# Merging the two key halves of a windowed attention's scores ahead of the softmax, and parting them on GpSimd behind it

### What is the reference?

```python
N_HEADS, WINDOW = 16, 32        # head width 8, 16 windows in a sequence
Kw, Vw = win(Kb), win(Vb)       # a window's keys: the 32 of the window before it, then its own 32
scores = einsum('bhncd,bhnkd->bhnck', Qb, Kw) / sqrt(Dh)
qi = arange(32)[:, None]
kk = arange(64)[None, :]
band = (kk > qi) & (kk <= qi + 32)
mask = where((arange(N) == 0)[:, None, None], band & (kk >= 32), band)
scores = where(mask, scores, -inf)
p = softmax(scores, axis=-1)
o = einsum('bhnck,bhnkd->bhncd', p, Vw)
...
x = x + g * (o @ W_O + b_O) + (1 - g) * (states @ C_w)   # states: a linear recurrence over time
```

### What does the change do?

The mask's product is gone from TensorE, and each scores product starts its bank by itself. VectorE copies, by a predicate, the earlier half's score over the own half's where the key's place is behind the query (for the first window of a sequence: a large negative number); the maximum, the subtraction, the exponential and the transpose then work on 32 keys a head in place of 64. GpSimd multiplies each transposed block by two 0/1 masks and so writes the two halves that `pv` reads, unchanged in form. The sums over keys read the merged block, with half the products, and stand earlier in TensorE's order: the first half one chunk sooner, the second ahead of the last chunk's `pv`. Buffers are laid out anew (`wdrive`, `xrT`, `rowf`, `hh` and `tcmp` share other tiles), and two setup copies on GpSimd are gone and one fill is new.

```diff
-    q, k = p[:, None] % W, np.arange(2 * W)[None, :]
-    band = (k > q) & (k <= q + W)
-    c[:, C_MASK:C_MASK + 2 * W] = np.where(band & (k >= W), 0.0, NEG)
-    c[:, C_MASK + 2 * W:C_MASK + 4 * W] = np.where(band, 0.0, NEG)
+    a, w = p[:, None] % W, np.arange(W)[None, :]
+    c[:, C_MASK:C_MASK + W] = w > a
+    c[:, C_MASK + W:C_MASK + 2 * W] = a > w
+    c[:, C_MASK + 2 * W:C_MASK + 3 * W] = a <= w
...
-            pool.tensor_copy(identb[:, :], ident).then_inc(pool_setup, 1)
-            pool.tensor_copy(maskb[:, :], const[:, C_MASK:C_MASK + 4 * W]).then_inc(pool_setup, 1)
...
+            pool.memset(neg[:, :], NEG).then_inc(pool_const, 1)
...
+            def split(b, c):
+                pool.wait_ge(dve_pT, NCH * b + c + 3)
+                if c == 0:
+                    pool.wait_ge(pe_pv, b + 1)
+                    if b == 0:
+                        pool.wait_ge(pe_place, 1)
+                k = slice(2 * c, 2 * c + 2)
+                pool.tensor_tensor(pT[:, k, :, :, :].rearrange("p a g s q -> p (a g) s q"),
+                                   pS[:, k, :, :].rearrange("p a g q -> p (a g) q").unsqueeze(2).to_broadcast(
+                                       [P, 2 * HG, 2, W]),
+                                   const[:, C_MASK + W:C_MASK + 3 * W].rearrange("p (s q) -> p s q", s=2).unsqueeze(1
+                                       ).to_broadcast([P, 2 * HG, 2, W]), ALU.mult).then_inc(pool_pT, 1)
...
             def attend(b, beside):
                 for n in range(4):
                     beside(n)
+                for c in range(NCH):
+                    split(b, c)
                 if b:
                     add_y(b)
...
             def sums(out, h):
 
                 q, k = slice(h * SEQ // 2, (h + 1) * SEQ // 2), slice(h * NBLK // 2, (h + 1) * NBLK // 2)
-                for s in range(2):
-                    for g in range(HG):
-                        last = mm(out[g * W:(g + 1) * W, q], const[:, C_BLK:C_BLK + W], pT[:, k, g, s, :],
-                                  start=(s == 0), stop=(s == 1), skip_group_check=True)
+                for g in range(HG):
+                    last = mm(out[g * W:(g + 1) * W, q], const[:, C_BLK:C_BLK + W], pS[:, k, g, :],
+                              start=True, stop=True)
                 last.then_inc(pe_den, 1)
...
                         pe.wait_ge(dve_sub, NCH * b + c + 1)
-                        m0 = maskb[:, 0:4 * W].rearrange("p (a k) -> p a k", a=2).unsqueeze(2).to_broadcast([P, 2, HG, 2 * W]) \
-                            if c == 0 else maskb[:, 2 * W:4 * W].unsqueeze(1).to_broadcast([P, 2 * HG, 2 * W])
-                        mm(S[c % 2][:, :], identb[:, :], m0, start=True, stop=False, skip_group_check=True)
                         for k in range(2):
                             j = 2 * c + k
                             for m in range(4):
                                 last = mm(S[c % 2][m * W:(m + 1) * W, k * 256:(k + 1) * 256],
                                           qT[:, j * W:(j + 1) * W], kx[:, m, :, j * W:(j + 2) * W],
-                                          start=False, stop=(k == 1), skip_group_check=True)
+                                          start=True, stop=True)
                         last.then_inc(pe_scores, 1)
...
                         n = c - 3
-                        pe.wait_ge(dve_pT, NCH * b + n + 3)
+                        if n == NCH - 1:
+                            pe.wait_ge(act_gate, b + 1)
+                            pe.wait_ge(dve_pT, NCH * b + NCH + 2)
+                            sums(GB, 1)
+                        pe.wait_ge(pool_pT, NCH * b + n + 1)
                         if n:
                             pv(2 * n - 1, False)
                         last = pv(2 * n, n == 0)
-                        if n == NCH - 3:
+                        if n == NCH - 4:
                             pe.wait_ge(act_drive, b + 1)
                             sums(GC, 0)
                 last = pv(NBLK - 1, False)
                 last.then_inc(pe_pv, 1)
-                pe.wait_ge(act_gate, b + 1)
-                sums(GB, 1)
...
                         s3 = S[c % 2][:, :].rearrange("p (u k) -> p u k", u=8)
+                        own = s3[:, :, W:2 * W]
+                        behind = const[:, C_MASK:C_MASK + W].bitcast(I32).unsqueeze(1)
                         v.wait_ge(pe_scores, NCH * b + NCH + c + 1)
-                        v.tensor_reduce(smax[:, c % 2, :], s3, AX_X, ALU.max).then_inc(dve_max, 1)
+                        if c == 0:
+                            v.copy_predicated(own[:, 0:HG, :], behind.to_broadcast([P, HG, W]),
+                                              neg[:, :].unsqueeze(1).to_broadcast([P, HG, W]))
+                            v.copy_predicated(own[:, HG:8, :], behind.to_broadcast([P, HG, W]),
+                                              s3[:, HG:8, 0:W]).then_inc(dve_merge, 1)
+                        else:
+                            v.copy_predicated(own, behind.to_broadcast([P, 8, W]), s3[:, :, 0:W]).then_inc(dve_merge, 1)
+                        v.wait_ge(dve_merge, NCH * b + c + 1)
+                        v.tensor_reduce(smax[:, c % 2, :], own, AX_X, ALU.max).then_inc(dve_max, 1)
                         v.wait_ge(dve_max, NCH * b + c + 1)
 
                         if c >= 2:
                             v.wait_ge(act_exp, NCH * b + c - 1)
-                        tt(sc[:, c % 2, :].rearrange("p (u k) -> p u k", u=8), s3,
-                           smax[:, c % 2, :].unsqueeze(2).to_broadcast([P, 8, 2 * W]), ALU.subtract
+                        tt(sc[:, c % 2, :].rearrange("p (u k) -> p u k", u=8), own,
+                           smax[:, c % 2, :].unsqueeze(2).to_broadcast([P, 8, W]), ALU.subtract
                            ).then_inc(dve_sub, 1)
                     if c >= 1:
                         i = c - 1
                         v.wait_ge(act_exp, NCH * b + i + 1)
-                        v.transpose(pT[:, 2 * i:2 * i + 2, :, :, :].rearrange("p a g s q -> p (a g s q)"),
+                        v.transpose(pS[:, 2 * i:2 * i + 2, :, :].rearrange("p a g q -> p (a g q)"),
                                     pr[:, i % 2, :]).then_inc(dve_pT, 1)
```

More of the change, by code:

```diff
@@ L39 @@
 C_MASK = C_BLK + W
-C_RESET = C_MASK + 4 * W
+C_RESET = C_MASK + 3 * W
 C_IE = C_RESET + E * T
@@ L143, in program @@
         ow = sb("ow", [P, D])
-        wdrive = sb("wdrive", [P, D])
+        wdrive = bw
         wv = sb("wv", [P, D])
-        identb = sb("identb", [P, P], BF16)
-        maskb = sb("maskb", [P, 4 * W], BF16)
+        neg = sb("neg", [P, W])
         ones = sb("ones", [P, P])
@@ L173, in program @@
         oid = sb("oid", [P, NT], I32)
-        tcmp = sb("tcmp", [1, NT, E])
         texpf = sb("texpf", [1, 2, NT])
@@ L188, in program @@
         smax = sb("smax", [P, 2, 8])
-        sc = sb("sc", [P, 2, 512])
-        pr = sb("pr", [P, 2, 512])
-        xrT = pr
+        sc = sb("sc", [P, 2, 8 * W])
+        pS = sb("pS", [P, NBLK, HG, W])
+        pr = sb("pr", [P, 2, 8 * W])
         pT = sb("pT", [P, NBLK, HG, 2, W])
@@ L201, in program @@
         ln2 = sb("ln2", [P, 8, TB])
-        hh = sb("hh", [P, SEQ])
+        hh = oT
         hT = sb("hT", [P, SEQ])
@@ L208, in program @@
         inblk = onehot[:, K * T * P:K * T * (P + NT)].rearrange("p (n s) -> p n s", s=NT)
-        rowf = sc[0:RP, 0, 0:R_N]
+        xrT = mix[:, 0:2, :]
+        rowf = mix[0:RP, 2, 0:R_N]
         ET = E * T
@@ L219, in program @@
         logitq = vT[:, :]
+        tcmp = early[0:1, 13 * ET:13 * ET + NT * E].rearrange("p (t e) -> p t e", e=E)
         cmpj = early[:, 11 * ET:11 * ET + E * MB].rearrange("p (e j) -> p e j", e=E)
@@ L291, in program @@
         dve_sub, dve_pT, dve_rden, dve_oT = sem("dve_sub"), sem("dve_pT"), sem("dve_rden"), sem("dve_oT")
+        dve_merge, pool_pT = sem("dve_merge"), sem("pool_pT")
         dve_attn, dve_h, dve_acc = sem("dve_attn"), sem("dve_h"), sem("dve_acc")
@@ L414, in _ @@
             pool.memset(ones[:, :], 1.0).then_inc(pool_const, 1)
+            pool.memset(neg[:, :], NEG).then_inc(pool_const, 1)
             pool.memset(kx[:, :, :, 0:W], 0.0).then_inc(pool_const, 1)
-            pool.wait_ge(pool_const, 3)
+            pool.wait_ge(pool_const, 4)
             pool.wait_ge(w_in, 64)
@@ L432, in _ @@
                                ).then_inc(pool_setup, 1)
+            pool.wait_ge(pool_setup, 4)
+            pool.tensor_copy(rowp[:, :], rowf).then_inc(pool_setup, 1)
+            pool.wait_ge(pool_setup, 5)
+            pool.tensor_tensor(rowf, rowf, rowp[:, :], ALU.subtract).then_inc(pool_setup, 1)
             pool.wait_ge(pool_setup, 6)
-            pool.tensor_copy(rowp[:, :], rowf).then_inc(pool_setup, 1)
+            pool.tensor_copy(rowp[QR:2 * QR, :], rowf[QR:2 * QR]).then_inc(pool_setup, 1)
             pool.wait_ge(pool_setup, 7)
-            pool.tensor_tensor(rowf, rowf, rowp[:, :], ALU.subtract).then_inc(pool_setup, 1)
```

(14 more changed lines are left out.)

### Where does the old version spend its time?

One profiled execution on the slowest core, in us unless ns is written; L12 is line 12 of the kernel. 1 busy time (PEld: TensorE's weight loads), 2 busy tenths in 40 slices (PEclk: granted clock), 3 DMA queues, 4 the chain that ended last, 5 costly groups with the idle time before them and its releaser, 6 DMA issues.

```text
span 287.8 us, 6195 instructions
## 1 busy us (share of the span) xinstructions
PE 210.0 (73%) x2247; PEld 153.7 (53%) x2247; DVE 203.8 (71%) x544; ACT 150.5 (52%) x351; POOL 113.4 (39%) x112
## 2 busy tenths in 40 slices
PE   0047502088969999896999998979999979677800
PEld 0032301085539988553879783546997835336600
DVE  3895899605998715999852179998224399985994
ACT  1057630165359788734674795355577933538300
POOL 1450000865005777720565766035642430241550
PEclk9997975559999999999999999999999999999955
DMA  6736000876003998830156877004666009100004
GB/s 198 191 112 181 0 1 2 295 281 191 5 2 95 278 298 317 229 105 0 39 176 201 224 217 257 7 3 126 183 197 191 27 21 267 30 1 2 0 0 146
DMA packets 23024, 36.68 MB, mean 127 GB/s; under 512 B 2833, under 2 KB 16402, under 8 KB 22994
## 3 DMA queue, kind: packets, MB, share of 16 engines
q1 hardware_dynamic: 20498, 31.17, 35.1%
q0 software_dynamic: 2496, 5.12, 6.3%
HBM read 30.58 MB, written 5.70 MB: 126 GB/s over the span
## 4 chain that ended last, share of the span: by engine, by line
DVE 42%; PE 37%; issue 10%; DMA 5%; ACT 3%; POOL 2%; SPq 0%; DVEq 0%; POOLq 0%
PE S L882 10%; PE EO L893 10%; DVE smax L1087 7%; DVE sc L1092 6%; DVE pT L1098 5%; DVE rden L1103 5%; DMA xg<-token_rows,gid 3%; PE OV L865 2%; DVE pT L1017 2%; PE GA L858 2%; DMA x<-in_x 2%; DVE pT L1020 2%; PE GB L858 2%; DVE xhat L962 1%; DVE comb L1199 1%
## 5 line engine op out<-in xcount | busy, mean ns | idle before, releaser
L478 POOL DMA_INDIRECT xg<-token_rows,gid x39 | 42.4, 1088 | 65.2 <-DVE gid L1033 31.5
L485 POOL DMA_INDIRECT expert_rows<-eo,oid x39 | 42.7, 1095 | 33.8 <-DVE eo L1163 29.2
L646 ACT ACTIVATE heT<-S,pk 128x128 f32<-128x128 f32 x156 | 44.8, 375 | 9.7 <-PE S L882 9.2
L1163 DVE TENSOR_TENSOR eo<-EO,pk 128x128 f32<-128x128 f32 x39 | 11.3, 289 | 52.6 <-PE EO L893 48.0
L882 PE MATMUL S<-xeT,pk 128*128 128x128 f32 x312 | 44.0, 287 | 0.0
L893 PE MATMUL EO<-pk,heT 128*128 128x128 f32 x312 | 42.4, 279 | 0.6 <-DVE eo L1163 0.6
L613 ACT ACTIVATE pr<-sc 128x512 f32<-128x512 f32 x32 | 20.2, 630 | 42.4 <-DVE sc L1092 42.4
L882 PEld LDWEIGHTS S<-xeT,pk 128*128 128x128 f32 x312 | 40.6, 203 | 1.6 <-issue 1.4
L893 PEld LDWEIGHTS EO<-pk,heT 128*128 128x128 f32 x312 | 38.8, 195 | 1.1 <-ACT heT L646 0.6
L656 ACT ACTIVATE xeT<-XT,pk 128x128 f32<-128x128 f32 x39 | 18.1, 463 | 31.0 <-PE XT L874 30.7
L794 PE MATMUL S<-kx,qT 128*32 128x256 f32 x512 | 34.3, 385 | 0.0
(11 more groups left out here) (186 smaller groups left out, 354.6 us busy)
## 6 DMA issues: line engine op xcount, KB each, us to landing
pk<-in_pk SPq DMA_DIRECT2D x39, 579.0 KB, 5.2
token_rows<-xhat SPq DMA_DIRECT2D x8, 256.0 KB, 3.4
pk<-expert_rows SPq DMA_DIRECT2D x8, 256.0 KB, 4.9
x<-in_x SPq DMA_DIRECT2D x4, 256.0 KB, 3.7
xg<-token_rows,gid POOLq DMA_INDIRECT x39, 4.6
expert_rows<-eo,oid POOLq DMA_INDIRECT x39, 4.6
m<-in_m SPq DMA_DIRECT2D x2, 256.0 KB, 4.5
out<-comb SPq DMA_DIRECT2D x2, 256.0 KB, 2.5
```

Source lines behind the costliest of these rows:

```text
L478: pool.indirect_dma_start(xg[:, u, :], None, xh_d, bass.IndirectOffsetOnAxis(ap=gid[:, t:t + 1], axis=0)).then_inc(row_in[u], 16)
L485: pool.indirect_dma_start(es_d, bass.IndirectOffsetOnAxis(ap=oid[:, t:t + 1], axis=0), eo[:, u, :], None).then_inc(row_out[u], 16)
L646: ins = act.activation(heT[:, u, c * P:(c + 1) * P], S[u][:, c * P:(c + 1) * P], ACT.Gelu, bias=pk[:, b1 + c:b1 + c + 1])
```

### What were the times without the change?

| | before |
|---|---|
| median of 3 runs | 288.24 us (287.03 to 289.55) |
| the profiled execution: its time, its span | 289.63 us, 287.8 us |
| busy, share of the span: TensorE (PE) | 210.0 us, 73% |
| VectorE (DVE) | 203.8 us, 71% |
| ScalarE (ACT) | 150.5 us, 52% |
| GpSimd (POOL) | 113.4 us, 39% |
| chain that ended last, by engine | DVE 42%, PE 37%, issue 10%, DMA 5% |
| stretch 121.0 to 140.9 us (second sequence, 8 chunks and the two reciprocals), 19.90 us | DVE busy 19.48, PE 17.38, ACT 8.61, POOL 5.10 |
| granted TensorE clock in that stretch | 1.00 |

### What happened to the run time?

New time over old: 0.9898, so faster.

| | before | after |
|---|---|---|
| median of 20 runs | 288.62 us (287.03 to 292.24) | 285.38 us (283.31 to 287.62) |
| ratio, 95% interval | | 0.9898 (0.9869 to 0.9927) |
| the profiled execution: its time, its span | 289.63, 287.8 us | 287.62, 285.8 us |
| mean granted TensorE clock of the runs | 0.923 (the profiled one); 0.918 to 0.939 (19 later ones) | 0.893 to 0.915 |

The kernel became 1.0% faster. The profiled execution of after is the longest of its 20 runs, so its trace shows more of what was lost than a typical run does.

The account below looks back on a forecast made before the run. VectorE was taken to bound the kernel where the change acts. Terms of -12 (chunks), +1 (extra copies), +3 (GpSimd loop) and +4.5 (queued splits) made about -3.5 us: 285.0 us predicted, range 280.0 to 292.0.

Parts of the forecast that it names:

- Priced from neighbouring shapes: VectorE's 256-column operations and the unpriced predicated copy were put at 0.42 us each, GpSimd's split at 1.28 us.
- Saving per chunk: On VectorE a chunk was to go from 2.05 to about 1.67 us, 0.38 less, 12 us over 32 chunks.
- The extra copy of a first chunk: On VectorE, one more copy in each sequence's first chunk was to take some 1 us back.
- TensorE's lost mask product lies off the path: In the chunks, dropping the mask's product from TensorE was to bring no time, as it lay off the path.
- A loop through GpSimd costs 3 us in the chunks: Transpose, split, values, scores and merge were to take 1.64 us a chunk, so hiccups would stall VectorE: about 3 us lost.
- The queue of two splits delays the first output by 1.1 us a sequence: At each sequence's end two splits queue on GpSimd; the first output waits some 1.1 us, 4.5 us over four sequences.
- The moved sums give nothing back: The halved, earlier sums over keys on TensorE were to gain nothing, since the reciprocals were not waiting for them.

### Why was the prediction right?

The prediction was 285.0 us, faster by a little over 1%; the kernel took 285.38 us, 3.2 us less than the 288.62 before. The direction and the main mechanism held. That the time came out within 0.4 us is partly luck: the saving was put 0.9 us too high, a loss of 3 us inside the chunks did not come, and a loss of about that size to TensorE's clock was not foreseen.

**Main cause.** VectorE paced the chunks of the attention, and the merge made a chunk 0.33 us shorter for it: from 1.92 to 1.59 us, 10.1 us over the 32 chunks with the extra copy of each first chunk. About two thirds of that were given back, most of it at the end of each sequence, where TensorE waits for GpSimd's last two splits (the products that part a transposed block into its two key halves): with these splits left out, the kernel took 280.55 us in place of 285.38.

**Priced from neighbouring shapes: right.** The prediction took the operations at 256 columns, and the predicated copy that no row priced, at 0.42 us, and the split at 1.28. They took 0.42 to 0.44, 0.40 and 1.28 us. The Trainium skill, page "GPSIMD Engine Reference", section 3.1, gives GpSimd's two-input operation some 2.6 cycles an element at 1.2 GHz, by which I estimate 1.11 us for 512 columns before dispatch. The trace agrees, with 1.28 us in all, broadcast operands or not.

**Saving per chunk: a little too high.** The prediction added durations up, 2.05 us against 1.67, a saving of 0.38. The starts show 1.92 against 1.59. VectorE starts an operation about 0.08 us before the last one ends when it doesn't depend on it (the transpose at 126.03 us, behind a subtraction from 125.69 that lasts 0.42), and 0.03 or 0.04 after it when it does (the maximum at 125.23, behind a copy from 124.80 that lasts 0.40). The merge adds an operation with a dependent neighbour, which hides nothing. The extra copy of a first chunk was put at 1 us in all; it cost some 0.3 (0.51 us from the first copy to the maximum, where other chunks need 0.43).

**TensorE's lost mask product lies off the path: right.** With the mask's product alone left out of the old kernel, chunks still took 1.92 us, and the kernel 288.65 us against 288.24 for the old kernel beside it, ratio 1.0021 (0.9992 to 1.005). The clock was lower in the chunks of the first and the last sequence (0.92 and 0.89, where it had been 1.00), which took 0.2 us more in the last and no longer in the first.

**A loop through GpSimd costs 3 us in the chunks: wrong.** The prediction held that a chunk's scores would come late, because they follow earlier splits and products by the values. Apart from 0.21 us ahead of the very first chunk, VectorE never waited in the chunks of the changed kernel's trace. The loop was priced at 1.64 us a chunk against VectorE's 1.67, which by its own figures at most ties; there was nothing to take off for it.

**The queue of two splits delays the first output by 1.1 us a sequence: right.** VectorE idled 1.05 to 1.32 us there in the four sequences, for want of products by the values, and where the clock held, the stretch from the first reciprocal to the subtraction of the recurrence's output grew by 1.00 us, from 5.12 to 6.12.

**What it costs beyond that: missed.** TensorE's waits for the splits, 1.15 us the longest in the second sequence (0.92 before, for a transpose), were taken as idle time and nothing more. In three of the four sequences of the profiled execution the granted clock of that stretch fell from 1.00 to between 0.61 and 0.77, the lower of its two levels (1.2 in place of 2.4 GHz) for part of it. Those stretches took 6.95 to 7.31 us, 0.8 to 1.1 more than the old 5.17 with 1.00 for the wait. Behind the last one TensorE stayed at 0.50, and the first layer of the dense part, which bounds that place, ended 2.3 us later: its products took 18.2 us in place of 15.8 over the kernel. That is about 5 us in that execution, the longest of 20. Among the runs, five with a mean clock of 0.914 to 0.915 took 283.3 to 284.7 us, seven at 0.893 to 0.894 took 285.5 to 287.6, and the eight between took 284.5 to 287.6. The mean alone does not tell the time: the old kernel without the mask's product had 0.902 to 0.922 and took as long as the old kernel with 0.918 to 0.939. The Trainium skill, page "TensorE: Matmul & The Clock Gate", part 1, says of the clock that "the default state is throttled, and activity releases the throttle". The trace agrees in part: all four ends held the clock in the old kernel, three lost it with the longer waits, and the first held it through a wait as long.

Two runs part these losses. With the last two splits of each sequence left out, the kernel took 280.55 us, 4.8 less than with the change whole, and the ends took 5.2 to 5.4 us, the first three at full clock. With the splits kept and TensorE's waits before them filled with products that nobody reads, the first three ends held the clock at 1.00 and took 6.1 to 6.2 us; this kernel's time, 284.02 us, lies 1.4 us under the changed kernel's, but the intervals overlap. So the split wait's 1.0 us a sequence is shown. That the waits also take the clock is likely, but not shown: both runs kept it at the first three ends, of which the changed kernel had lost it at two, but each of these is a single execution, and with the sums over keys put back and no wait filled the clock held at two of the three as well. TensorE's lighter load in the chunks does not explain the falls: it was busy for 10.1 us of 13.05 in the changed kernel's second sequence (13.3 of 15.59 before), and for 10.3 of 13.05 where the last splits were left out and the clock held.

In the last sequence neither of the two runs kept the clock. The chunks there ran at 0.88 and took 1.2 and 1.6 us longer, the end ran at 0.96 and 0.90, and the stretch behind it at 0.61 and 0.72. So it is not shown that the 2.3 us lost behind the last end come from the splits.

The split wait costs about 1.0 us a sequence, 4 us in all, and the rest, some 3 us in a typical run, is put down to the clock (10.1 - 4 - 3 gives the 3 us gained). This last figure is a remainder, not a measurement, and may hold other things.

**The moved sums give nothing back: wrong once the rest of the change is in.** The prediction argued that no reciprocal was waiting for the sums over keys. With the sums alone put back to their old places the changed kernel took 286.95 us, 1.6 us more (the intervals just overlap), and reciprocals waited for them by 0.15 to 0.36 us. The argument held for the old kernel; at their old places the sums now stand behind products by the values that wait for splits, 1.15 us the longest.

### What carries over to other kernels?

When work is taken off the engine that paces a loop and handed to an idle one, the loop's rate is the easy part: price the last rounds, in which the helper's work no longer hides behind anything and queues. Then look at what the waiting engine does next: a wait on TensorE may be followed by a lower clock for the products behind it, in that stage and the next, as at three of the four ends here. Add up starts rather than durations: neighbours that depend on each other don't overlap.

### What did the runs show of the hardware?

A predicated copy in PSUM, 128x256 f32 with a broadcast mask, took 0.40 us, no more than a plain two-operand operation of that size (0.42); 128x128 took 0.28 to 0.29. The fall of TensorE's clock varied from sequence to sequence of one execution (1.00, 0.75, 0.77, 0.61 in four like stretches, with the longest wait 1.15 or 1.16 us in each), and from run to run (means of 0.893 to 0.915 over 20).

At the start of the last sequence's chunks TensorE waited 2.50 us for VectorE in all five kernels without the mask's product (1.83 in the old kernel with it). Two kept the clock at 1.00 through the chunks: the changed kernel (13.04 us) and the one with the sums put back (13.28). Three lost it there: the old kernel without the product (0.89), the changed kernel without the last splits (14.29 us at 0.88) and the one with the waits at the ends filled (14.62 at 0.88). What decides that stays open.
